# Attention blocks on TensorE: the product with v ahead of the previous block's output product

### What does this kernel compute?

```python
h = _layernorm(x, axis=-1) * (1 + ca) + sa
x = x + ga * attention(h, w_qkv, w_o)
h = _layernorm(x, axis=-1) * (1 + cb) + sb
x = x + gb * mlp(h, ...)                    # gate, up, down dequantised from int4

def attention(hidden_states, w_qkv, w_o):   # NH, NKV, D = 32, 8, 128; G = 4
    qkv = hidden_states @ w_qkv
    ...
    scores = jnp.einsum('bqhgd,bkhd->bhgqk', q, k) * scale
    bias = -slopes[:, :, None, None] * sqrt_dist      # -inf above the diagonal
    attn = jax.nn.softmax(scores + bias[None], axis=-1)
    out = jnp.einsum('bhgqk,bkhd->bqhgd', attn, v).reshape(B, S, NH * D)
    return out @ w_o
```

### What was edited?

In all steps except a head's last one, the call that issues the output product of block n-1 moves from ahead of the optional v projection and of block n's product with v to behind them. No instruction is added or removed, and all waits on semaphores stay as they are inside the two functions. The order on VectorE, ScalarE, GpSimd and SyncE is unchanged.

```diff
                     if n == BOUND_UNIT and not final:
                         pe.wait_ge(proj_split, it * NF + (group_index(*fill) + EARLY))
                         bound_sum(it + 1, bound_bank())
-                    if n > 0:
-                        output_product(it, n - 1)
                     if fill_v(hd, i):
                         project(it, *fill_v(hd, i))
                     attend(it, n)
+                    if n > 0:
+                        output_product(it, n - 1)
                 elif hd == A or not final:
                     project(it, "k", hd + 1, 0, 0)
                     project(it, *fill)
```

### What does the profiler show before the change?

The page is one execution under the profiler, slowest core; times in us unless marked ns, Lnnn a source line. Parts: engine busy times, 40 slices in busy tenths (PEclk is TensorE's granted clock), DMA queues, the critical chain, the costliest instruction groups (busy, mean ns, idle before and its releaser), DMA issues.

```text
span 1098.4 us, 15592 instructions
## 1 busy us (share of the span) xinstructions
PE 1069.6 (97%) x5078; PEld 813.2 (74%) x5078; DVE 768.3 (70%) x1753; ACT 576.0 (52%) x1090; POOL 478.1 (44%) x452
## 2 busy tenths in 40 slices
PE   6899999999999999999999999999999989999998
PEld 3687777777887777778877776887777447888786
DVE  6578768784777588668767775777588746767545
ACT  3256657663766476556655664665476623333212
POOL 2372525452524365343435552525352445555321
PEclk9999999999999999999999999999999989999999
DMA  7246655874756476727573875466549852333131
GB/s 262 80 92 148 132 122 105 164 138 88 147 108 139 103 156 133 146 58 147 121 165 72 169 132 110 95 141 136 100 86 185 180 129 63 97 89 94 57 113 77
DMA packets 397153, 134.05 MB, mean 122 GB/s; under 512 B 332210, under 2 KB 386354, under 8 KB 397074
## 3 DMA queue, kind: packets, MB, share of 16 engines
q1 hardware_dynamic: 394914, 129.27, 55.2%
q10 hardware_dynamic: 2160, 3.79, 1.0%
HBM read 55.38 MB, written 2.13 MB: 52 GB/s over the span
## 4 chain that ended last, share of the span: by engine, by line
PE 88%; DVE 4%; DMA 2%; SPq 2%; POOL 1%; ACT 1%; issue 1%; ACTq 0%; DVEq 0%
PE ps L1434 17%; PE ps L1436 17%; PE ps L1435 17%; PE ps L1571 5%; PE ps L1572 5%; PE ps L1573 5%; PE ps L1584 5%; PE ps L1585 5%; PE ps L1586 5%; PE ps L1688 2%; PE ps L1689 2%; PE ps L1690 2%; DMA pt_even<-p 1%; SPq L507 1%; DVE p L1222 1%
## 5 line engine op out<-in xcount | busy, mean ns | idle before, releaser
L859 ACT ACTIVATE rows<-rows,low 128x128 f32<-128x128 f32 (+7 forms) x256 | 196.2, 767 | 99.0 <-DVE low L1201 98.6
L1201 DVE CUSTOM_DVE_ANT_0 rows<-ps,sdist,consts 128x128 f32<-128x128 f32 (+7 forms) x256 | 204.4, 815 | 57.3 <-PE ps L1436 54.4
L1222 DVE SCALAR_TENSOR_TENSOR p<-rows,inv_up,p 128x128 f16<-128x128 f32 (+5 forms) x192 | 178.3, 930 | 19.1 <-ACT p L876 16.7
L876 ACT ACTIVATE p<-rows,inv_up 128x128 f16<-128x128 f32 (+5 forms) x192 | 148.1, 771 | 55.3 <-DVE inv_up L1215 54.4
L690 POOL TENSOR_SCALAR rows<-rows,inv_up 128x128 f32<-128x128 f32 (+3 forms) x64 | 52.4, 818 | 275.8 <-DVE inv_up L1215 275.8
L1434 PE MATMUL ps<-k_hi,q_hi 128*128 128x512 f32 (+4 forms) x384 | 141.5, 369 | 4.0 <-DVE k_lo L1183 2.9
L1434 PE MATMUL ps<-h_hi,w_hi 128*128 128x512 f32 x320 | 129.7, 405 | 4.0 <-DVE h_lo L1091 4.0
L1436 PE MATMUL ps<-k_hi,q_lo 128*128 128x512 f32 (+4 forms) x384 | 131.4, 342 | 0.0
L1435 PE MATMUL ps<-k_lo,q_hi 128*128 128x512 f32 (+4 forms) x384 | 131.3, 342 | 0.0
L1435 PE MATMUL ps<-h_lo,w_hi 128*128 128x512 f32 x320 | 127.1, 397 | 0.0
L1436 PE MATMUL ps<-h_hi,w_lo 128*128 128x512 f32 x320 | 127.0, 397 | 0.0
(11 more groups left out here) (165 smaller groups left out, 2290.2 us busy)
## 6 DMA issues: line engine op xcount, KB each, us to landing
w_raw<-w_qkv_dram SPq DMA_DIRECT2D x72, 256.0 KB, 3.4
wo_raw<-w_o_dram SPq DMA_DIRECT2D x8, 1024.0 KB, 5.8
wmod<-w_mod_dram ACTq DMA_DIRECT2D x3, 1024.0 KB, 7.6
wmod<-w_mod_dram SPq DMA_DIRECT2D x12, 256.0 KB, 3.6
q<-gate_q_dram SPq DMA_DIRECT2D x40, 64.0 KB, 2.4
z<-z SPq DMA_DIRECT2D x20, 128.0 KB, 4.8
q<-up_q_dram SPq DMA_DIRECT2D x40, 64.0 KB, 3.7
qd<-down_q_dram SPq DMA_DIRECT2D x10, 256.0 KB, 3.4
```

What stands on the lines that cost most here:

```text
L859: nc.scalar.activation(e, e, ACT.Exp, scale=-1.0, bias=low[:, i % 2, g:g + 1], accum_out=rowsum[:, i % 2, g:g + 1]).then_inc(exp_done, 1)
L876: ins = nc.scalar.activation(pair_of(h, 0, w), row_of(h, w), ACT.Copy, scale=inv_up[:, i % 2, g:g + 1])
L1201: dve.tensor_tensor_reduce(out=halves(row_of(h, w), nb), in0=ps[:, bank:bank + nb, 0:wb], in1=halves(sdist[:, S - w:S], nb), scale=consts[ ...
L1222: dve.scalar_tensor_tensor(out=pair_of(h, w, 2 * w), in0=row_of(h, w), scalar=inv_up[:, i % 2, g:g + 1], in1=pair_of(h, 0, w), op0=ALU.mul ...
```

### What were the times without the change?

| | |
|---|---|
| median of 3 runs | 1102.57 us (1101.28 to 1104.44) |
| the profiled execution | 1100.18 us, span 1098.4 us |
| TensorE busy | 1069.6 us, 97% of the span |
| VectorE, ScalarE, GpSimd busy | 70%, 52%, 44% |
| share of the chain that ended last | TensorE 88%, VectorE 4%, DMA 2% |
| granted TensorE clock, mean | 0.992 |

### Did it help?

The edit hardly moved the run time (+0.15%).

| | before | after |
|---|---|---|
| median of 20 runs each | 1102.91 us | 1104.48 us (1102.3 to 1106.72) |
| ratio | | 1.0015, 95% interval 1.0008 to 1.0022 |
| the profiled execution: time, span | 1100.18, 1098.4 us | 1102.3, 1100.5 us |
| TensorE busy | 1069.6 us | 1067.1 us |
| granted TensorE clock, mean | 0.992 | 0.992 |

What follows compares the result with a forecast made beforehand. TensorE, busy 97% of the span, was taken as the bound, so the change could gain only from its waits. Sum: 1102.6 + 5.6 + 1 = about 1109 us, likeliest 1108, range 1103.5 to 1113.5 us.

Steps and rivals of the forecast that it cites:

- both waits: Last pair's head B, no projection fill: TensorE's waits for transposed weights (1.10 and 1.99 us) each grow by 2.8 us, 5.6 us together.
- The second wait: The 1.99 us wait for transposed weights in the last pair's head B, claimed to grow by 2.8 us.
- absorbs little: End of attention: the 5.1 us wait for o_lo ends a VectorE chain that shifts with the last step, so absorbs little.
- The first wait: The 1.10 us wait for transposed weights in the last pair's head B, claimed to grow by 2.8 us.
- The step between: Between the two waits, two steps apart: a wait gives the next transposes time, but with about no margin, nothing taken off.
- The 1 us added for margins missed in other steps: Steps elsewhere, where the margin for transposes to land is thin but positive: 1 us added for those that miss it.
- the step that the prediction read: Second pair: last transpose issued by 447.4 us, landing some 3.5 us after its issue begins; output product starts at 451.5 us.
- mostly hidden: VectorE adds the output product at a step's end, up to 0.7 us in front of the next softmax, mostly hidden.
- The rival: Last pair's transposes paced by DMA, later output product in idle time, 5.1 us wait shrinks 5 us: about 1098 us; faster 0.05.

### Why the prediction missed the size

A step is one pass of TensorE's loop: the scores of the next block, the output product of the block before, and the product of the block's softmax weights with v, for which DMA transposes must have landed. Steps 11 to 14 of the last pair of heads have no projection besides.

**The direction and the place were right.** The prediction said that the output product covers the landing of the transposed weights, and that moving it behind the product with v exposes them in the last pair's head B, where no projection fills the step. With the old order put back in the last pair's steps 11 to 14 alone the kernel takes 0.9994 of the time before (0.9983 to 1.0005), against 1.0015 for the change in full: the loss is there.

**The main cause of the measured 1.6 us.** In the last pair's steps 11 to 13 the changed kernel loses 2.9 us (36.5 against 33.6 us, and 36.4 us in a second trace), and it gains 1.2 us in the steps before. The first of these figures has a spread: the three traces with the old order in all three steps have 32.8, 33.6 and 34.2 us, and a third with the changed order, in which the clock fell, has 38.3 us. Of the 2.9 us, 1.55 are the longer wait for block 12's transposes (1.10 to 2.65 us), and 1.3 are waits of the scores for VectorE (0.20 to 0.93 us in step 11, 0.58 to 0.68 in step 12, none to 0.49 in step 13).

**The step that failed: both waits grow by 2.8 us, 5.6 us in all.** They grew by 1.55 and 0.54 us, and only the first is paid. Three things were wrong with it.

- The second wait, in step 14, is not on the path. The prediction held that the wait of 5.05 us for o_lo at the end of attention "absorbs little", because its chain would shift with the last step. That chain does not start at the last step's end. It runs through the SyncE queue: scores of block 15 at the start of step 14, its four transposes, the loads of the first MLP weights that stand among and behind them, VectorE's dequantisation and the split. VectorE's wait of 13.89 us on those loads was in the trace before. With the changed order in step 14 alone the wait there became 2.98 us, the clock fell, and the time stayed within 1.0006 (0.9996 to 1.0016). From the start of step 14 to the MLP it is 48.9 to 50.2 us in all nine traces, whichever order step 14 has, and the wait for o_lo absorbs the difference: 3.9 to 8.0 us. A mean of 49.6 us for the six with the changed order and of 49.1 us for the three with the old one leaves room for half a microsecond.
- The second wait hardly grew. The prediction took the landing of the transposes as independent of the order. TensorE came to the wait of step 14 2.7 us earlier within the step (6.21 against 8.95 us after its start), but the last transpose, issued 0.4 us earlier within the step, took 1.8 us less to land. From its issue to the start of the product it is 4.7 to 5.0 us in all six traces with the changed order in step 14, and 5.9 to 6.5 us in the three with the old one. In the 4 us behind that issue the DMA engines moved 233 to 251 GB/s in the six and 150 to 171 GB/s in the three. Why is not shown.
- The first wait grew by 1.55 us, not 2.8: TensorE reached it only 2.55 us earlier instead of 2.9, as steps 11 and 12 had already lost time to VectorE, and block 12's last transpose landed 1.0 us sooner in this execution (841.70 against 842.70 us, issued at 837.25 and 837.19). From the last issue to the start of the product it took 4.2 to 5.9 us in the five traces with the changed order in step 12 and at most 4.1 to 5.6 us in the four with the old one, so in step 12 the spread is there in both. One look at a 1.10 us wait does not fix a price to better than a microsecond.

**The step between.** The prediction took nothing off for the extra time that a wait in step 12 gives the transposes of step 13, since step 13 "has about no margin". The missing margin was real. With the old order in step 12 alone put back, in the traced execution step 12 lost its long wait and step 13 gained one of 2.07 us; steps 11 to 13 took 36.50 us as with the change in full. So in that trace removing one of the long waits brought out another: their prices don't add.

**The 1 us added for margins missed in other steps.** Measured: -1.2 us, and no wait for transposes in any step of the first three pairs. The margin held in all of them; most steps there repeat to a few hundredths of a microsecond from trace to trace. In the step that the prediction read, the last transpose was issued at 445.90 us and landed 4.4 us later, 1.2 us before the output product began. The gain was not foreseen, as the prediction looked for waits only near the end: 0.7 us come from steps 1 and 2 of the first pair (10.38 and 12.55 us before, 10.60 and 11.65 after), where TensorE had waited 0.6 us for o_lo in front of an output product; that wait is gone. Each later pair gains some 0.15 us (210.15 to 210.00 us): two steps of each became 0.15 to 0.18 us shorter (24.14 to 23.96 and 24.11 to 23.96 us) and two 0.21 us longer, beside smaller shifts. Why was not looked into.

**VectorE's addition in front of the next softmax, "mostly hidden".** True where a projection fills the step. Without the fill it is part of the 1.3 us above: addition and statistics, 1.6 us, start with the next step's scores, and the third query head's scores wait for the bank. My later reading, that the same VectorE work cost 0.8 us behind step 14, fell: with the addition moved behind the split, the stretch from step 14 to the MLP took 49.56 us against 48.98.

**The rival.** The strongest way to the other side named the shrinking 5 us wait and 1098 us. The wait did take up what step 14 lost; it could not reach back to steps 11 to 13, because the scores of block 15, from which its chain starts, come after them. With the changed order in step 12 alone the kernel took 1.0025 of the time before (1.0015 to 1.0036).

### What carries over to other kernels?

Work that needs nothing fresh, put in front of a wait, is worth the part of the wait that it covers; before pricing its removal, count how many of the waits in a row can be long at once, since each gives the next one time. How long a transfer takes to land was read with the old order; with the new one it can differ, as in step 14 here. A late wait absorbs what comes before it only as far back as the instruction from which its own chain departs, so follow that chain through the DMA queue (here from an idle VectorE to loads that stand behind transposes) before saying that it absorbs little or all. And look for waits over the whole trace: the one that paid for part of this change was at its start.

### What did the runs show of the hardware?

TensorE's granted clock fell to half behind some waits and not behind others of about the same length, and where it fell in step 12 the step's two products took 1.6 to 2.9 us more. In step 12 it stayed up behind idle times of 0.96 to 2.65 us and fell behind 2.90, 3.25 and 3.77 us; in step 13 it stayed up behind 2.07 us; in step 14 it fell behind 1.99 us in the trace before and behind 2.69, 2.98 and 3.07 us in three of the experiments, and stayed up behind 2.53 and 2.35 us in the two traces of the changed kernel. So the length of the wait alone does not settle it. The products of step 12 took 5.99 us with the clock up, and 7.55, 7.68 and 8.84 us with the fall. At the lower level (granted clock 0.50 from 843 to 845 us) the matmuls of 512 columns started 0.43 us apart, here in the kernel with the changed order in step 12 alone:

```profile
842.70 0.63 PE L1572 MATMUL ps<-pt_even,v 128*128 128x512 f16 x1
843.12 0.63 PE L1573 MATMUL ps<-pt_even,v 128*128 128x512 f16 x1
...
845.60 0.38 PE L1573 MATMUL ps<-pt_even,v 128*128 128x512 f16 x1
845.82 0.38 PE L1571 MATMUL ps<-pt_even,v 128*128 128x512 f16 x1
```

The Trainium skill, in "TensorE: Matmul & The Clock Gate", section "Wait — 56ns, not 53.3ns?", gives 426.7 ns between starts at 512 columns with the clock down and about 216 ns with it up; by that page the trace agrees, with 0.42 to 0.43 us and 0.22 us.
